# Expert stage of a decoder layer: two page numbers in each word that ScalarE reads, and the page of zeros inside the 256

### Which function is being tuned?

```python
def _L0_ffn_ref(hidden_states, gate_w, experts_w1, experts_w2, shared_gate_up, shared_down):
    E, I, K = (64, 176, 6)
    x = hidden_states.reshape(-1, orig_shape[-1])
    probs = jax.nn.softmax(x @ gate_w.T, axis=-1)
    topk_w, topk_idx = jax.lax.top_k(probs, K)
    topk_w = topk_w / jnp.sum(topk_w, axis=-1, keepdims=True)
    combine = jnp.sum(jax.nn.one_hot(topk_idx, E, dtype=x.dtype) * topk_w[..., None], axis=1)
    h = jax.nn.silu(jnp.einsum('th,eih->tei', x, experts_w1))
    y = jnp.einsum('tei,ehi->teh', h, experts_w2)
    routed_out = jnp.einsum('teh,te->th', y, combine)
    gu = x @ shared_gate_up.T
    g, u = jnp.split(gu, 2, axis=-1)
    shared_out = jax.nn.silu(g) * u @ shared_down.T
    return (routed_out + shared_out).reshape(orig_shape)

x = _layernorm(x + _L0_attn_ref(...), axis=-1)
x = _layernorm(x + _L0_xattn_ref(x, ctx_2048, ctx_2048, ...), axis=-1)
x = _layernorm(x + _L0_ffn_ref(...), axis=-1)
```

### Which lines change?

Page 255 becomes the page of zeros (`SPARE`). There are 4096 x 6 / 128 = 192 full pages at most, and each of the 64 experts can leave less than one page partly filled, so page 255 is never given to an expert. `expert_rows` gets 257 pages in place of 260, the 65th fill falls away, and POOL waits for 64 fills. In the table, the number of a page (0 to 255) stands in place of its first row, and two of them in one word: L1434 becomes two operations, a scaling to page numbers and a sum of 256 times the odd ones and the even ones. ACT so has two words for a quad, takes the two pages out of each with a shift and a mask, and multiplies by 128 for the row. `then` is called in both rounds, behind the first stage, and loads the words of that round alone.

```diff
-    listd = nc.dram_tensor("expert_rows", ((BLOCKS + FILL) * P, ROW), F32, kind="Internal").ap()
+    listd = nc.dram_tensor("expert_rows", ((BLOCKS + 1) * P, ROW), F32, kind="Internal").ap()
...
-                    for l, f in lags:
+                    for n, (l, f) in enumerate(lags):
...
-                            if then is not None:
-                                then()
-                                then = None
+                        if n == 0 and then is not None:
+                            then(s)
...
-                    def load_ahead():
-                        for n in range(2 * per):
+                    def load_ahead(s):
+                        for n in range(s * per, (s + 1) * per):
                             eng.reg_load(ahead[n], table[0:1, bass.ds(i * (2 * per) + (first_q + 2) * per + n, 1)])
...
-            sp.dma_start(listd[BLOCKS * P:(BLOCKS + FILL) * P, :].rearrange("(h p) n -> p h n", p=P), zeros[:])\
-              .then_inc(sem("filled"), 16)
...
-            def load_rows(k, u, *rows_of):
+            def load_rows(k, u, *pages_of_two):
...
-                    act.dma_start(ur[:, 4 * u + v, :], listd[bass.ds(rows_of[v], P), :]).then_inc(sem(f"ur_ld{u}"), 16)
+                    word = pages_of_two[v // 2]
+                    page = word >> 8 if v % 2 else word & 255
+                    act.dma_start(ur[:, 4 * u + v, :], listd[bass.ds(page * P, P), :]).then_inc(sem(f"ur_ld{u}"), 16)
...
-            quads(act, [(0, load_rows), (3, y_evac), (2, silu)], (load_rows,), order, 4, BLOCKS * P + 1)
+            quads(act, [(0, load_rows), (3, y_evac), (2, silu)], (load_rows,), order, 2, 1 << 16)
...
-            pool.wait_ge(sem("filled"), 16 * (2 * NT + 1))
+            pool.wait_ge(sem("filled"), 16 * 2 * NT)
...
-            done(dve.tensor_scalar(order[:], ps_order[0:1, :], float(BLOCKS * P), None, ALU.add))
+            done(dve.tensor_scalar(order_f[:], ps_order[0:1, :], 1.0 / P, float(SPARE), ALU.mult, ALU.add))
+            by_two = order_f[:].rearrange("p (g f) -> p f g", f=2)
+            done(dve.scalar_tensor_tensor(order[:], by_two[:, 1, :], 256.0, by_two[:, 0, :], ALU.mult, ALU.add))
```

More of the change, by code:

```diff
@@ L49 @@
 NOWHERE = 1 << 20
+SPARE = BLOCKS - 1
 HUGE = 3e38
@@ L319, in decoder_layer @@
         packed = sb("packed", [1, BW // 4], I32)
-        order = sb("order", [1, BW], I32)
+        order_f = sb("order_f", [1, BW])
+        order = sb("order", [1, BW // 2], I32)
         first = sb("first", [1, E + 1], I32)
@@ L1410, in _ @@
             done(dve.tensor_reduce(page_list[:, 1:ORD], hit_pages, AX, ALU.add))
-            dve.tensor_scalar(page_list[:, 1:ORD], page_list[:, 1:ORD], float(-BLOCKS * P), None, ALU.add)               .then_inc(sem("page_list_done"), 1)
-            dve.tensor_scalar(page_list[:, 0:1], iota_p[0:E, 0:1], float(P), float(-BLOCKS * P), ALU.mult, ALU.add)               .then_inc(sem("page_list_done"), 1)
+            dve.tensor_scalar(page_list[:, 1:ORD], page_list[:, 1:ORD], float(-SPARE * P), None, ALU.add)               .then_inc(sem("page_list_done"), 1)
+            dve.tensor_scalar(page_list[:, 0:1], iota_p[0:E, 0:1], float(P), float(-SPARE * P), ALU.mult, ALU.add)               .then_inc(sem("page_list_done"), 1)
             dve.wait_ge(sem("first_ready"), 1)
```

### What does the profiler show before the change?

How to read it: one execution, slowest core, us unless ns; L and a number is a source line. 1 busy time by engine, 2 the same in 40 slices (tenths; PEclk the granted TensorE clock), 3 DMA queues, 4 the chain that set the end, 5 groups by cost and what they waited for, 6 DMA issues and landing times.

```text
span 1209.6 us, 32503 instructions
## 1 busy us (share of the span) xinstructions
PE 941.3 (78%) x8988; PEld 804.7 (67%) x8988; DVE 790.5 (65%) x2415; ACT 411.2 (34%) x1061; POOL 549.6 (45%) x780
## 2 busy tenths in 40 slices
PE   5699999997978888888886789999999999990000
PEld 4577777775768878878874667777777777770000
DVE  5477777774436766766766556666666666655996
ACT  2355555563224444444431022222222222220211
POOL 1022222221005777777776155555555555553553
PEclk9899999998989999999997799999999999995555
DMA  7445555552312333332242566667667666636994
GB/s 231 128 148 170 177 180 180 180 176 60 88 37 81 105 107 106 104 108 104 95 152 83 152 189 202 203 199 220 205 201 219 214 208 213 203 116 226 317 300 148
DMA packets 136713, 197.61 MB, mean 163 GB/s; under 512 B 18413, under 2 KB 111590, under 8 KB 136680
## 3 DMA queue, kind: packets, MB, share of 16 engines
q1 hardware_dynamic: 68728, 104.58, 28.0%
q10 hardware_dynamic: 47920, 41.09, 12.1%
q0 software_dynamic: 20032, 51.55, 11.7%
HBM read 105.76 MB, written 95.58 MB: 166 GB/s over the span
## 4 chain that ended last, share of the span: by engine, by line
PE 49%; ACTq 11%; issue 11%; DVE 11%; ACT 7%; POOL 4%; DMA 4%; DVEq 2%; SPq 0%; POOLq 0%
PE psum L712 7%; ACTq L175 6%; PE psum L535 6%; PE psum L773 5%; PE psum L750 5%; ACTq L971 4%; PE psum L590 3%; PE psum L524 3%; PE psum L767 3%; PE psum L754 2%; PE psum L678 2%; DVE arena L1158 2%; PE psum L783 2%; POOL pair_rs L1049 2%; PE psum L615 2%
## 5 line engine op out<-in xcount | busy, mean ns | idle before, releaser
L1084 POOL DMA_INDIRECT expert_results<-arena,udest x224 | 222.0, 991 | 215.9 <-issue 185.1
L1066 POOL DMA_INDIRECT expert_rows<-row,dest x192 | 188.4, 981 | 69.1 <-issue 61.2
L1462 DVE COPY arena<-arena 128x896 f32 x224 | 132.1, 651 | 56.1 <-PE psum L754 52.2
L750 PE MATMUL psum<-arena 128*128 128x256 f32 x448 | 112.5, 394 | 20.9 <-ACT arena L985 20.8
L976 ACT ACTIVATE arena<-psum 128x512 f32<-128x512 f32 x56 | 33.5, 598 | 257.3 <-issue 138.4
L773 PE MATMUL psum<-arena 128*128 128x128 f32 x896 | 116.6, 284 | 0.0
L1037 POOL TENSOR_TENSOR xnb<-xn,c_bout 128x256 f32<-128x256 f32 x32 | 23.4, 730 | 201.9 <-DVE ln_r L1168 189.1
L773 PEld LDWEIGHTS psum<-arena 128*128 128x128 f32 x896 | 105.9, 194 | 9.8 <-issue 9.8
L750 PEld LDWEIGHTS psum<-arena 128*128 128x128 f32 x448 | 81.6, 192 | 37.7 <-ACT arena L985 27.2
L1444 DVE COPY arena<-psum 128x512 f32<-128x512 f32 x112 | 72.1, 686 | 36.7 <-PE psum L783 31.7
L712 PE MATMUL psum<-x2t,c_sgu 128*128 128x128 f32 x768 | 92.7, 278 | 0.0
(11 more groups left out here) (204 smaller groups left out, 2009.3 us busy)
## 6 DMA issues: line engine op xcount, KB each, us to landing
expert_rows<-zeros SPq DMA_DIRECT2D x65, 536.0 KB, 4.8
arena<-expert_rows ACTq DMA_DIRECT2D x224, 134.0 KB
arena<-in_w_experts SPq DMA_DIRECT2D x64, 448.0 KB
arena<-expert_results SPq DMA_DIRECT2D x32, 768.0 KB, 5.4
xn<-in_x SPq DMA_DIRECT2D x32, 128.0 KB, 2.1
cbt<-in_ctx_t SPq DMA_DIRECT2D x32, 128.0 KB, 2.1
cn<-in_ctx SPq DMA_DIRECT2D x32, 128.0 KB, 2.1
xt<-in_x_t ACTq DMA_DIRECT2D x30, 128.0 KB, 4.6
```

Source lines behind the costliest of these rows:

```text
L750: pe.matmul(ps_uy[:, v, :], uhm[:, 4 * u + v, :], uw[:, 4 * u + v, 2 * (IM + IQ) + D:UW], start=True, stop=False)
L1066: pool.indirect_dma_start(listd, bass.IndirectOffsetOnAxis(ap=dest[u][:, j:j + 1], axis=0), row[u][:], None).then_inc(sem(f"scatter{u}"), 16)
L1084: pool.indirect_dma_start(yd, bass.IndirectOffsetOnAxis(ap=udest[u][:, v:v + 1], axis=0), uy[:, 4 * u + v, :], None, bounds_check=T * K - ...
L1462: dve.tensor_copy(uw[:, 4 * u + v, :], ring[:, bass.ds(e & (WS - 1), 1), :].rearrange("p a n -> p (a n)"))\
```

### What were the times without the change?

| | us |
|---|---|
| device time, median of 3 runs | 1211.62 (1211.07 to 1213.22) |
| device time of the profiled execution | 1211.47 |
| its span | 1209.6 |
| PE busy in the span | 941.3 (78%) |
| DVE busy | 790.5 (65%) |
| POOL busy | 549.6 (45%) |
| ACT busy | 411.2 (34%) |
| of it: expert loop, 715.0 to 1066.4 | 351.4, PE busy 329.2 |

### Faster or slower?

New time over old: 0.9733, so faster.

The changed kernel takes 1180.53 us (median of 4 runs, 1176.63 to 1182.58) beside 1212.42 for the kernel before (4 runs, 1211.07 to 1215.16). The ratio is 0.9733, with an interval of 0.9708 to 0.9758. The profiled execution took 1182.11 us, its span is 1180.3.

The account below looks back on a forecast made before the run. Eight loads on ACT's queue were taken to delay every other round of a loop otherwise bound by PE. From 1211.5 us, 31.7 (loop) and 0.7 (tables) went off and 2.0 (stalls) on: 1181.1, range 1177 to 1195, 8 in 10.

Parts of the forecast that it names:

- The bound: Expert loop: ACT's eight page-number loads delay evacuation L976 in every other round; without them PE sets rounds of 6.78 us.
- The loop's term: Expert loop: 52 rounds at 6.78 us instead of 7.39 on average take 31.7 us off 384.3.
- stalls that stay: PE in the loop: two or three stalls like the 0.79 us one at L767 remain, costing 2 us.
- the ring: Scatter, landing, DVE conversion and copies, PE over three rounds: 0.86 us to spare; as rival 1186 to 1208, chance 0.25.
- The sum: Whole profiled execution: 1211.5 - 31.7 - 0.7 + 2.0 = 1181.1 us.
- ACT's slack: ACT's queue in each round: 1.50 us to spare before its second silu, L985, would no longer be waiting for PE.
- S: Start of a round's first PE matmul, L750 (L748 after the change); a round is one quad, forecast at 6.78 us.
- The rival with slower arithmetic: ACT between row loads: 0.53 us more per page makes the kernel slower, 1226 at 0.6; chance of slower 0.05.
- The tables: Before the first row load: one more DVE operation, 0.35 us, and two words read instead of four; together -0.7 us.
- limit of 5.41: Scatter landing in the loop: above 5.41 us, each further microsecond costs a third of one per round, 17.3 us in 52.
- a landing of 6.35: Scatter in the loop: estimate from the skill's HBM latency, 0.94 us over the limit, giving a time of 1195.
- What was costed at nothing: One fill fewer, DVE's register load moved to the second round, and the four-slot ring of expert weights: no cost.

Follow-up runs that it names:

- eight_loads: Changed kernel with six more word loads in each round, eight in all, into registers nothing in the loop uses: 1216.59 us, ratio 1.0039.
- zero_page: Kernel before with only the page of zeros moved to page 255, one fill fewer and 257 pages: 1211.36 us, ratio 1.0.
- after_again: The changed kernel run once more, unaltered, on the same chip as a further variant: 1179.55 us, ratio 0.9742.
- own_round: Kernel before with four whole words loaded in each round, not eight in the first; no packing: 1186.14 us, ratio 0.9801.
- packed_together: Changed kernel with the four packed words of both rounds loaded in the first round, as before: 1186.72 us, ratio 0.9805.
- the run with the ring freed: Kernel before with four words loaded each round, plus DVE's conversion L1474 moved behind the next round's copies from PSUM: 1182.46 us, ratio 0.9751.
- late_scatter: Changed kernel with two small power operations on POOL ahead of each quad's four scatters: 1222.74 us, ratio 1.0078.

### Why was the prediction right, step by step?

**The bound** was named by the chain and the earlier trace rows, and holds. With the loads moved and halved ACT ends no round; with eight in every round (`eight_loads`) it ends every second one again, and some of the others. Each half of the edit was also run alone.

**The loop's term**, -31.7 with +2.0 for stalls that stay, so -29.7, measured -31.77. A round without a stall takes 6.75, not 6.78: the 6.78 came from a round that began behind a wait, where L750 took 1.99 and not 1.97. That gives 52 x 0.03 = 1.6 us more. The residual stalls of the ring came to 0.53 + 0.62 = 1.15 in the profiled execution. With both, 384.3 - 52 x 6.75 - 1.15 = 32.2 would be expected, 0.4 more than measured.

About 1.5 us of the 31.77 are not the loads' but the clock's. The L750 of 3.49 us, which the prediction put down to the loop's first iteration, ran at a granted clock of 0.50, 1.2 GHz, for 3.41 us, behind PE's standstill of 2.86 (columns of the earlier trace rows):

```profile
698.34:701.75 3.41, 3.06 (x7) 2.50 (x8) 1.08 (x5) 0.30 (x1) 2.41 (x3) 0.50 0.74 219
```

In `zero_page` the same matmuls took 1.99 behind a standstill of 2.85, at a granted clock of 1.00, and the 52 rounds 382.48; against those the change is worth 30.0. In the changed kernel, which has no such standstill, the clock stays at 1.00 through the loop.

**The sum**, 1181.1 for the profiled execution, which took 1182.11, came this close partly by luck: the loop gave 2.1 us more than its net term and the first quads 1.1 that were not in the sum, and the stages that the change leaves alone took 4.2 more in this execution than in the one before.

**ACT's slack** was set too wide. L976 was to start at S + 3.37 and starts at S + 3.60 at the median, up to S + 4.16. Row loads begin at S + 0.50, not + 0.41 (812.12 - 811.62), and four take 2.0 in place of 1.84, because the arithmetic of a page costs 0.05 more on each pitch. The rival with slower arithmetic needed ten times that. So the first scatter of a quad stands at S + 5.7 (810.59 - 804.87), where S + 5.1 was said. None of it reached PE, since S + 4.87 was the limit.

**The tables**, -0.7, measured -0.65. The chain in order of time has the added operation of 0.30 behind the old one, and two words read in place of four, some 0.55 for each:

```profile
665.03 0.43 DVE order_f L1434
665.49 0.30 DVE order L1436
...
667.42 0.29 ACTq L142
...
668.84 0.36 ACTq L971
```

**The ring** was the right first rival, and nearer than 0.86 us of room made it look. The chain of the second stall shows a landing beyond the limit of 5.41 that the prediction gave, from a fourth scatter that began at S + 9.72 (821.34 - 811.62) where its legs make S + 9.00:

```profile
821.34 5.80 DMA expert_results<-arena,udest
```

Longer landings than the 4.55 of the earlier trace rows are nothing new, though: the prediction took its longest from two links. Measured as there, from the start of a quad's fourth scatter to L1474, the kernel before has 788.38 - 782.55 = 5.83:

```profile
782.55 0.98 POOL L1084 DMA_INDIRECT expert_results<-arena,udest  x1 [0.30 <-issue]
```

```profile
788.38 0.17 DVE L1474 TENSOR_SCALAR udest<-uplace_s 128x4 int32<-128x4 f32 x1 [0.76 <-DMA expert_results<-arena,udest]
```

and a second of 5.66 (987.51 to 993.17). The changed kernel's longest are 5.92 (814.47 to 820.39, the first of its two stalls) and 5.89 (821.34 to 827.23). From a fourth scatter's start to the last landing of its quad the median is 3.2 us in both traces (scatters from 700 to 1040); by that measure the longest are 5.80 and 5.90, and in two more executions of the same loops 5.90 (`zero_page`) and 5.43 (`after_again`). So landings did not grow as the DMA share went from 0.68 to 0.73, which is what the rival needed; what changed is which of the long ones PE meets. Before, those of 5.83 and 5.66 stopped nothing. Now two in 53 rounds stop PE, in `own_round`, where the ring starts 0.75 later, five, in `packed_together` eight. Two loads in each round keep the ring's start early; for `own_round` the run with the ring freed shows it, for `packed_together` it is argued from the waits. The Trainium skill, DMA: Bandwidth & Descriptors, section Latency and other measured facts, led in the prediction to a landing of 6.35; no trace here shows one that long in the loop, and the time it gave, 1195, did not come.

**What was costed at nothing** was nothing that can be measured: the fill (`zero_page`), DVE's register load in the second round (its copies of weights, L1464, wait for PE's L752 in 40 rounds), and the weights' ring, where SP still waits 120.4 us for DVE, as against 158.5 in the earlier trace rows.

Not shown: what makes one landing of a quad's scatters 2.4 us long and another 5.9 within one execution. No run changed the DMA load alone.

### What carries over to other kernels?

Reads of registers and addresses of DMAs are not counted as busy, and they can end a round all the same: look for the engine whose evacuation is released by "issue", and add up what its queue does between the last wait and that instruction. When such a load is taken away, spreading it over the rounds and making less of it gain nearly the same alone; what the second one buys is room in the next ring, which can be had as well by moving one small instruction behind the one that PE waits for. Before adding to an engine that shows idle time, count its need per round: POOL had 1.6 us to spare, not the 40% of the loop that its busy time leaves.

### What was not expected of the hardware?

POOL's scatter waits for the copy from SBUF to SBUF that DVE is at, to its end, and for no more than that one. Of the changed kernel's scatters L1084 most take 0.98; the first of the quad at 831.23 takes 1.32 and begins amid copies:

```profile
831.23 1.32 POOL L1084 DMA_INDIRECT expert_results<-arena,udest  x1 [2.29 <-issue]
832.85 1.00 POOL L1084 DMA_INDIRECT expert_results<-arena,udest  x1 [0.30 <-issue]
```

The copies, from DVE's timeline:

```profile
830.53 2.47 DVE L1464 COPY arena<-arena 128x896 f32 x4 [0.16 <-DMA arena<-in_w_experts]
```

By the trace's single records, one of the four takes 0.61 to 0.63 us in most cases. The one that runs at 831.23 ends 0.46 later, and the scatter 0.86 after that, while the copies behind it still run. It is the same in all 37 scatters of this execution that begin during a copy, more than 0.03 us after its start, and have more than 0.13 us of it ahead of them: each lasts the rest of that copy and 0.85 to 0.88 more (with a rest of 0.17, 0.31 and 0.57 it takes 1.03, 1.18 and 1.45).

The Trainium skill, SBUF — State Buffer, section SBUF: two separate sides, says that a DMA issued from POOL's queue gets no descriptors while such a DVE copy of 32-bit numbers runs, since POOL is locked out of a port that both share. The trace agrees, in size too, for one copy at a time; the copies behind it hold the scatter no further. So the price stays small: the mean of all 224 scatters went from 0.99 before to 1.02. In `late_scatter` the small operation on POOL took 0.97 in place of 0.55 beside four copies that lasted 2.23.
